# Fourteen instead of thirteen tables picked by one-hot matmuls, picked ids replicated in the input layout, ScalarE's one-hot rows made two tables ahead

### Which function is being tuned?

```python
e = jnp.stack([tbl_0[ids[:, 0]], ..., tbl_31[ids[:, 31]]], axis=1)   # 512 x 32 x 128
dot = jnp.einsum('bnd,bmd->bnm', e, e)                               # all pairs of features
z = dot[:, iu, ju]                                                   # upper triangle, 496 values
h = jnp.concatenate([z, dense_ctx], axis=1)                          # 512 x 512
h = jnp.maximum(h @ W_top1 + b_top1, 0.0)
h = jnp.maximum(h @ W_top2 + b_top2, 0.0)
y = h @ W_top3                                                       # 512 x 1
```

### Which lines change?

One more table is picked (a third with 1250 rows), so that 18 instead of 19 are gathered: 118 one-hot chunks instead of 108, 72 gathers instead of 76, 13 turns among the picks instead of 12. ScalarE makes 29 one-hot chunks instead of 27. The ids of the picked tables lie in DRAM once per partition, and the broadcast in the transfer is gone. The ids of the first two tables are issued on ScalarE's queue, ahead of its first work. ScalarE makes the one-hot chunks of a table two iterations ahead instead of one.

```diff
--- before.py
+++ after.py
@@ -8,7 +8,7 @@
         1250, 12500, 1250, 1250, 1250, 12500, 12500, 1000, 1000, 1000, 1250, 1250, 1000, 1000,
         1000, 1250, 1250, 1250]
 
-PICK = 13
+PICK = 14
 PICKED = sorted(range(F), key=lambda f: (ROWS[f], f))[:PICK]
 GATHERED = [f for f in range(F) if f not in PICKED]
 SLOTS = GATHERED + PICKED
@@ -33,7 +33,7 @@
 LOWS = [cut(KR[0], [PIECE])] + [cut(k, LOW_CUT) for k in KR[1:]]
 LOW0 = [sum(len(p) for p in LOWS[:t]) for t in range(PICK + 1)]
 
-BY_ACT = [0, 2, 2, 2, 2, 2, 2, 2, 2, 2, 2, 3, 4]
+BY_ACT = [0, 2, 2, 2, 2, 2, 2, 2, 2, 2, 2, 3, 3, 3]
 
 TWOS = -(-PICK // 2)
 ACT0 = [sum(BY_ACT[:t]) for t in range(PICK + 1)]
@@ -215,8 +215,7 @@
                 if t >= IDS_HELD:
                     sp.wait_ge(onehot_dve, by_dve(t - IDS_HELD + 1))
                     sp.wait_ge(away_ready, ACT0[t - IDS_HELD + 1])
-                sp.dma_start(pick_id[:, t % IDS_HELD, :],
-                             pick_ids[t:t + 1, :].broadcast_to([P, B])).then_inc(pick_ids_in[t], 16)
+                sp.dma_start(pick_id[:, t % IDS_HELD, :], pick_ids[:, t, :]).then_inc(pick_ids_in[t], 16)
 
             def table_load(t):
                 if t >= TABLES_HELD:
@@ -226,12 +225,12 @@
                              ).then_inc(table_in[t], 16)
 
             sp.dma_start(id_sb[:, :, :], row_ids).then_inc(row_ids_in, 16)
-            ids_load(0)
             first = picked[0:P * KR[0], :].rearrange("(p k) d -> p (k d)", k=KR[0])
             n = PIECE * D
             for j in range(PIECES0):
                 sp.dma_start(table[:, 0, n * j:n * (j + 1)], first[:, n * j:n * (j + 1)]).then_inc(piece_in[j], 16)
-            for t in range(1, PICK):
+            table_load(1)
+            for t in range(2, PICK):
                 ids_load(t)
                 table_load(t)
             for r in range(BLOCKS):
@@ -429,18 +428,21 @@
                     act.wait_ge(dots_stored[grp // 2 - 2], 64)
                 copy_dots(copy, grp, 0).then_inc(dots_act, 1)
 
+            for t in range(2):
+                act.dma_start(pick_id[:, t, :], pick_ids[:, t, :]).then_inc(pick_ids_in[t], 16)
             for j in range(PIECES0):
                 act.wait_ge(piece_in[j], 16)
                 n = PIECE * D
                 copy(high[:, 0, n * j:n * (j + 1)], table[:, 0, n * j:n * (j + 1)]).then_inc(high_ready, 1)
             act.wait_ge(less_row_ready, len(STEPS))
             make_away(1)
+            make_onehots(1)
             split_high(1)
             make_away(2)
             split_high(2)
             for t in range(PICK):
-                if t + 1 < PICK:
-                    make_onehots(t + 1)
+                if t + 2 < PICK:
+                    make_onehots(t + 2)
                 if t % 2 or t == PICK - 1:
                     pick_out(t // 2)
                 if t:
@@ -689,7 +691,8 @@
     return {
         "row_ids": np.ascontiguousarray(row_ids),
 
-        "pick_ids": np.ascontiguousarray(np.ascontiguousarray(ids[:, PICKED].T).view(np.int16)[:, ::2]),
+        "pick_ids": np.ascontiguousarray(np.broadcast_to(
+            np.ascontiguousarray(ids[:, PICKED].T).view(np.int16)[:, ::2], (P, PICK, B))),
         "tables": np.concatenate([tbl[f] for f in GATHERED]),
         "picked": np.concatenate([np.pad(tbl[f], ((0, P * k - ROWS[f]), (0, 0))) for f, k in zip(PICKED, KR)]),
         "context": np.ascontiguousarray(context),
```

### What does the profiler show before the change?

One profiled execution on the slowest core, in us unless ns is written; L12 is line 12 of the kernel. 1 busy time (PEld: TensorE's weight loads), 2 busy tenths in 40 slices (PEclk: granted clock), 3 DMA queues, 4 the chain that ended last, 5 costly groups with the idle time before them and its releaser, 6 DMA issues.

```text
span 156.6 us, 2541 instructions
## 1 busy us (share of the span) xinstructions
PE 116.9 (75%) x992; PEld 97.2 (62%) x992; DVE 74.9 (48%) x93; ACT 72.7 (46%) x112; POOL 76.9 (49%) x84
## 2 busy tenths in 40 slices
PE   0491990399994799957599559758339899999993
PEld 0371870278782678745487439656218799898972
DVE  1869959598894995599552002011001103323400
ACT  3369706978939929699934311312101210410031
POOL 3777764765784777377846720725760540000000
PEclk9999999569999569999999975899855899999999
DMA  3598752755467386872211210536330561005100
GB/s 88 143 363 269 221 183 65 192 183 143 152 186 209 78 251 220 208 268 54 50 50 31 52 34 4 167 71 160 83 94 2 110 167 29 4 18 158 29 0 1
DMA packets 10829, 18.76 MB, mean 120 GB/s; under 512 B 2417, under 2 KB 7281, under 8 KB 10818
## 3 DMA queue, kind: packets, MB, share of 16 engines
q1 hardware_dynamic: 7234, 12.44, 26.1%
q0 software_dynamic: 2432, 4.99, 13.3%
q10 hardware_dynamic: 1152, 1.18, 2.4%
HBM read 16.50 MB, written 2.13 MB: 119 GB/s over the span
## 4 chain that ended last, share of the span: by engine, by line
PE 61%; ACT 15%; issue 13%; another core or an unknown queue 4%; DMA 3%; SPq 1%; DVE 0%; ACTq 0%
PE two_ps L520 13%; PE two_ps L522 12%; PE free_ps L560 8%; PE two_ps L569 8%; PE two_ps L560 8%; ACT away L395 5%; PE turn_ps L536 5%; ACT high L375 4%; DMA home<-picked 3%; ACT emb L375 3%; ACT onehot L405 3%; PE free_ps L580 3%; PE two_ps L580 2%; PE two_ps L585 1%
## 5 line engine op out<-in xcount | busy, mean ns | idle before, releaser
L286 POOL DMA_INDIRECT rows<-tables,row_no x76 | 76.0, 1000 | 49.7 <-PE turn_ps L536 20.9
L520 PE MATMUL two_ps<-onehot,high 128*128 128x512 f32 x108 | 47.6, 441 | 23.4 <-ACT onehot L405 17.4
L308 DVE TENSOR_TENSOR onehot<-pick_id,free_ps 128x1536 fp32r<-128x1536 int16 (+2 forms) x30 | 47.6, 1588 | 7.1 <-PE two_ps L522 5.1
L522 PE MATMUL two_ps<-onehot,low 128*128 128x512 f32 x108 | 45.9, 425 | 0.0
L520 PEld LDWEIGHTS two_ps<-onehot,high 128*128 128x128 f32 x108 | 22.8, 211 | 30.7 <-issue 25.6
L522 PEld LDWEIGHTS two_ps<-onehot,low 128*128 128x128 f32 x108 | 22.8, 211 | 4.4
L295 DVE TENSOR_TENSOR low<-home,high 128x512 fp32r<-128x512 f32 (+1 forms) x30 | 19.0, 632 | 10.1 <-issue 6.6
L560 PE MATMUL free_ps<-emb 128*64 128x64 f32 x272 | 13.0, 236 | 9.0 <-issue 7.9
L375 ACT ACTIVATE emb<-two_ps 128x1024 f32<-128x1024 f32 (+1 forms) x7 | 10.3, 1465 | 18.1 <-PE two_ps L522 8.9
L395 ACT ACTIVATE away<-pick_id,less_row 128x512 f16<-128x512 int16 x27 | 17.7, 711 | 1.2 <-DMA pick_id<-pick_ids 1.2
L185 DVE COPY home<-free_ps 128x512 f32<-128x512 f32 x4 | 2.8, 691 | 30.0 <-remote 18.3
(11 more groups left out here) (32 smaller groups left out, 41.6 us busy)
## 6 DMA issues: line engine op xcount, KB each, us to landing
home<-picked SPq DMA_DIRECT2D x10, 512.0 KB
pick_id<-pick_ids SPq DMA_DIRECT2D x13, 128.0 KB, 3.0
w_sb<-w SPq DMA_DIRECT2D x3, 512.0 KB
home<-picked SPq DMA_DIRECT2D x2, 640.0 KB
dot_out<-home SPq DMA_DIRECT2D x10, 128.0 KB, 2.5
rows<-tables,row_no POOLq DMA_INDIRECT x76
dot_out<-home ACTq DMA_DIRECT2D x6, 128.0 KB, 2.5
pairs<-dot_out SPq DMA_DIRECT2D x10, 64.0 KB, 2.1
```

Source lines behind the costliest of these rows:

```text
L286: pool.indirect_dma_start(rows[:, k % ROWS_HELD, i, :], None, tables, bass.IndirectOffsetOnAxis(ap=row_no[:, c:c + 1], axis=0)).then_inc(r ...
L308: dve.tensor_tensor(onehot[:, c % HOT:c % HOT + n, :], ids, own, ALU.is_equal).then_inc(onehot_dve, n)
L520: pe.matmul(out, high[:, at, D * k:D * (k + 1)], onehot[:, c % HOT, :], start=(k == 0), stop=False)
L522: pe.matmul(out, low[:, at, D * k:D * (k + 1)], onehot[:, c % HOT, :], start=False, stop=(k == KR[t] - 1)).then_inc(picked_done, 1)
```

### How long did it take before?

| what | us |
| --- | --- |
| time, median of 3 runs | 162.79 (160.85, 162.79, 163.45) |
| time of the profiled execution | 158.58 |
| its span | 156.6 |
| busy: TensorE matmul, weight load | 116.9, 97.2 |
| busy: VectorE, ScalarE, GpSimd | 74.9, 72.7, 76.9 |

### What was expected?

It took the picks to be bound by the chain through ScalarE, not TensorE. First dot 3 us earlier plus about 1 us for one turn fewer made about 4 us: 162.8 to 158.7 us, 8 in 10 between 152.5 and 163.5.

### What happened to the run time?

New time over old: 0.9533, so faster.

Over ten runs each, the changed kernel takes 152.54 us (median; 150.93 to 155.70) and the kernel before 160.19 us (158.47 to 163.45). The ratio is 0.9533, with a 95% interval of 0.9471 to 0.9594. The profiled execution of the changed kernel took 153.53 us, its span is 151.7 us. Medians are over all runs, ratios and their intervals over each kernel's fast runs alone; the changed kernel's profile is of one of its slower runs, so the two spans lie 4.9 us apart where the medians lie 7.65.

What follows compares the result with a forecast made beforehand.

Steps and rivals of the forecast that it cites:

- Four gathers fewer are worth nothing, as GpSimd waits for turns.: Gathers on GpSimd: dropping four was put at no gain, since GpSimd waits for turns anyway.
- From the first dot product, where the picks end, the program is nearly unchanged.: From the first dot product, at 86.9 us before, to the end: program nearly unchanged.
- With ScalarE's one-hot rows two tables ahead both engines can run on, and the first dot comes 3 us earlier.: Picks: TensorE and ScalarE no longer stop for each other; first dot product at 84 us, 3 us earlier.
- ScalarE gets about 5.2 us more work.: ScalarE in the picks: two more away and onehot, one more high and turned copy, wider last copy; about 5.2 us.
- the 65 us: ScalarE's own work in the picks of the kernel before, about 65 us out of 79.
- the other side: Picks: stall stays, little idle time recovered, 5.2 us added work shows nearly whole; 166.5 us. Slower by over 2%: 0.13.
- One turn fewer behind the picks is worth about 1 us.: Behind the picks: one turn fewer there saves about 1 us.
- The ids.: Start of picks: earlier ids start the second table about 2 us sooner, already inside ScalarE's sum.

Runs made afterwards that it cites:

- the order alone: Kernel before (thirteen tables, old ids) with only ScalarE's one-hot rows made two tables ahead instead of one: 155.64 us, ratio 0.9743.

### Why the prediction had the direction right and the cause wrong

The time forecast was 158.7 us, 4.1 us below the first three runs of before, with a range down to 152.5. The kernel took 152.54 us, 7.65 us below the ten runs of before: the direction was right and the size about half. That the time lies inside the range, by 0.04 us, is luck, for what brought it there stood in the sum at nothing.

**The main cause.** The gain is the fourteenth picked table (a picked table is loaded whole and multiplied with one-hot rows; the rows of the others are gathered by GpSimd). It takes four gathers away, and these are missing beside the dot products, where a gather costs TensorE 1.06 to 1.39 us on average. In each kernel that makes all its gathers, 55 to 57 of them had started when the first dot product began, and four came behind the sixth dot group; so with 72 gathers instead of 76, about four fewer are left for the dots. The fourteenth table put alone into the kernel before took 150.04 us against 158.70: the picks stayed as long (86.6 against 86.9 us), and the dot products of the first six groups fell from 34.6 to 26.9 us, with 12 gathers beside them instead of 16. The fifth and sixth group alone, with four gathers beside them instead of eight, fell from 14.5 to 7.9 us. With all gathers beside the dots left out, the same matmuls took 12.9 us. Four gathers at the average cost are 4.2 to 5.6 us of the 7.7; what makes up the rest is open.

**"Four gathers fewer are worth nothing, as GpSimd waits for turns."** This step failed. (A turn is TensorE's transpose of gathered rows, which makes room for later ones.) The wait is real. Total us, times and longest, in the kernel before:

```profile
POOL rows L286 <- PE turn_ps L536: 20.9, 5, 7.0
```

In the changed kernel:

```profile
POOL rows L285 <- PE turn_ps L538: 21.0, 5, 6.8
```

But it tells only that the next gather comes no earlier. It doesn't tell what a running gather does to TensorE. In the trace of before, the chain behind the first dot had a row of "issue" pieces of 0.4 to 1.1 us between groups of one to six matmuls, and the prediction passed over them:

```profile
88.93 0.40 issue
89.55 0.49 issue
90.03 0.34 PE free_ps L560 x4
90.37 1.09 issue
```

They stand where gathers run: in the third and fourth dot group of the changed kernel they end at 103.5 us, about a microsecond after the last gather of a batch left GpSimd. With no gather beside them, the 128 matmuls of the first two groups ran through in 3.9 us, not in 11.

**From the first dot product, where the picks end, the program is nearly unchanged.** The instructions are; the time is not. That stretch of the program fell from 69.7 to 66.2 us in the profile of the whole change and to 61.3 with the fourteenth table alone.

**With ScalarE's one-hot rows two tables ahead both engines can run on, and the first dot comes 3 us earlier.** The mechanism exists and is not the gain. In the whole change TensorE's wait for ScalarE fell from 17.4 to 0.3 us, and the first dot came 1.4 us earlier; the order alone, with thirteen tables, brought it from 86.9 to 81.3 us. But the gathers kept their pace of one in 1.25 us, so that 18 instead of 16 ran beside the dots, which took 37.9 instead of 34.6 us: 3.3 of the 5.6 us went back. The order alone gave a ratio of 0.974 (0.962 to 0.987). On top of fourteen tables it gave nothing: with the order put back the kernel took 150.15 us, a ratio of 0.951 (0.942 to 0.959) where the whole change has 0.953 (0.947 to 0.959). In these two profiles the order brings the first dot 1.9 us forward (87.4 to 85.5) and makes the first six dot groups 5.1 us longer (25.6 to 30.7). With fourteen tables VectorE is busy for 69 of the 85.5 us of the picks and has taken ScalarE's place in the chain.

**ScalarE gets about 5.2 us more work.** It got 1.1: busy in the picks 60.5 us before, 61.6 with the fourteenth table alone. The two more `away` and `onehot` and the wider `high` are there, but the copies of a pair of tables became faster, three of them from 1.9 to 1.1 us, and the last, twice as wide, took 1.03 us as before. TensorE's wait for ScalarE's one-hot rows fell from 17.4 to 5.7 us with the fourteenth table alone, the order unchanged. The faster copies fit with this and with picks that hold a table more in the same time, but no run changed the copies alone. The prediction's own terms add up to 5.4 us rather than 5.2; the 65 us that it gave ScalarE in the picks of before is a sum of single instructions, of which the trace shows 60.5 us busy; and the 166.5 us that it named for the other side is 3.7 us above 162.8, less than the "nearly whole" 5.2.

**"One turn fewer behind the picks is worth about 1 us."** As a single turn it is not seen: with the last turn put back behind the first two groups, the changed kernel took 152.71 us against 152.54. The first two groups, which lost their gathers, fell from 11 to 3.9 us, and the fifth and sixth, beside eight gathers instead of four, rose from 8.8 to 14.1.

**The ids.** The prediction gave them nothing of their own, and nothing is seen, though ScalarE's first `away` began 1.9 us sooner (7.85 against 9.73 us): with thirteen tables and the order, 155.84 us with the new ids and 155.64 without; with fourteen tables and the old order, 150.15 with and 150.04 without.

What stays open is by which path a gather holds TensorE's stream up. The Trainium skill, in "Runtime: NRT & Kernel Launch", section "Instruction fetch mechanics", says that an engine's sequencer fetches its instructions with a DMA queue of its own and that crossing from one block of instructions to the next is mostly hidden. Without gathers the trace agrees (393 matmuls without a gap in 12.9 us); beside them something is not hidden, but no run here shows that it is the fetch. The profiles of the kernel before and of the one without late gathers list the same instruction transfers (8 packets of 0.13 MB in all on one queue, 3 of 0.02 MB on another), so beside gathers no more is fetched.

### What carries over to other kernels?

A gather that stands off the critical path can still slow an engine that is not waiting for it; read where gaps marked "issue" start and end against the transfers that run just then, before calling fewer transfers worthless. Making an early stage faster pays only if what runs beside the next stage gets done too; here a steady stream of gathers turned 3.3 of the 5.6 us that the picks gained into a loss beside the dot products. Undo each part of a bundled change alone: the part with the most obvious wait was not the one that paid.

### What did the runs show of the hardware?

A gather of 128 rows left GpSimd every 1.25 us (0.94 us busy, 0.30 us between). While a batch of them ran, the dot groups' stream of small matmuls first ran on for 33 to 67 matmuls and then came one to six at a time, at a mean cost of 1.06 to 1.39 us for each gather.

The cost includes clock: with gathers the granted clock of the middle stretch was 0.75 to 0.87, without them 1.00. In the kernel before, TensorE was busy for 1.7 of the 4.5 us from 88.9 to 93.4 us; from there to 97.0 us its granted clock was 0.50, the lower of its two levels (1.2 of 2.4 GHz), and 63 matmuls took 3.6 us where 64 took 2.04 at full clock.

The copies of picked pairs into `emb` (two neighbouring floats out of 32, for 512 samples) took two different times. In the kernel before they begin at floats 19, 21, 23, 25, 27, 29 of the 32, in this order (start us, us):

```profile
24.97 1.91 ACT L375 ACTIVATE emb<-two_ps 128x1024 f32<-128x1024 f32 x1 [6.38 <-remote]
35.81 1.13 ACT L375 ACTIVATE emb<-two_ps 128x1024 f32<-128x1024 f32 x1 [1.74 <-PE two_ps L522]
46.66 1.95 ACT L375 ACTIVATE emb<-two_ps 128x1024 f32<-128x1024 f32 x1 [2.36 <-PE two_ps L522]
58.60 1.13 ACT L375 ACTIVATE emb<-two_ps 128x1024 f32<-128x1024 f32 x1 [2.79 <-issue]
```

Counted from the start of a sample's 32 floats, the pairs that begin at 19, 23 and 27 cross a boundary of 16 bytes, and these took 1.91 to 1.98 us; the others took 1.13 us. With fourteen tables the first pair begins at float 18, no pair crosses, and all took 1.02 to 1.14 us. The Trainium skill, in "SBUF — State Buffer", section "Specifications (TRN2)", gives SBUF lines of 16 bytes and says that each cross to a new line pays a penalty; the trace agrees, with 0.8 us for 512 crossing pairs. No run moved the pairs without another change.
